# Later G products, an earlier x0 turn, regrouped ScalarE items, and a beginning with four single-tile units

### Which function is being tuned?

```python
e = jnp.stack([tbl_0[ids[:, 0]], ..., tbl_38[ids[:, 38]]], axis=1)    # 512 x 39 x 16
def _cin_layer(X0, Xi, W, b):                    # H = 128
    Wr = W.reshape(H, F0, Fi)
    return jnp.einsum('hjk,bjd,bkd->bhd', Wr, X0, Xi) + b[None, :, None]
Xi = X0 = e
for W, b in ((W0, b0), (W1, b1), (W2, b2)):
    Xi = _cin_layer(X0, Xi, W, b)
    res.append(Xi.sum(axis=2))
h = jnp.concatenate([jnp.concatenate(res, axis=1), dense_ctx], axis=1)    # 512 x 400
h = jnp.maximum(h @ W_top1 + b_top1, 0.0)
h = jnp.maximum(h @ W_top2 + b_top2, 0.0)
y = h @ W_top3
```

### Which lines change?

Units 2 and 3 are now single tiles like units 0 and 1, and tile 1 prepares one as well. 33 gathers go ahead of GpSimd's first sums instead of 40, and more follow in the first chunks. W1 arrives by two DMAs with a semaphore each. In the prologue VectorE and ScalarE take the parts of W1, of unit 0 and of unit 1 in another order, and TensorE issues selections among the products of layer 0, turns x0 last, and has more filler matmuls (`keep_clock`). In the body the G product moves from slot 8 to 9, the x0 turn from 36 to 35, the unit's turns and splits one and three slots later, and ScalarE's third group of a chunk from slot 6 to 5.

```diff
-UNITS = [(0, 1), (1, 1)] + [(t, 2) for t in range(2, TILES, 2)]
+UNITS = [(t, 1) for t in range(4)] + [(t, 2) for t in range(4, TILES, 2)]
-GROUPS = "ADDADDADAD"
+GROUPS = "ADDADADDAD"
-G_AT = 8
+G_AT = 9
-X0_AT = 36
+X0_AT = 35
-SPLIT_AT = [0, 3, 6, 9, 12]
-TURN_AT = [22, 31]
+SPLIT_AT = [3, 6, 9, 12, 15]
+TURN_AT = [23, 32]
-GATHERS_BEFORE = 40
-GATHERS_PER_CHUNK = [3] * 14 + [2, 3] * 25
-
-CLOCK_FIRST, CLOCK_BEFORE_TURNS, CLOCK_BEFORE_SUMS = 16, 12, 3
+GATHERS_BEFORE = 33
+GATHERS_PER_CHUNK = [4] * 3 + [3] * 16 + [2, 3] * 23
+
+CLOCK_FIRST, CLOCK_BEFORE_TURNS, CLOCK_BEFORE_SUMS, CLOCK_BEFORE_GROUPS = 16, 18, 3, 6
...
-    return unit_of(t + 2) if t % 2 == 0 and t + 2 < TILES else None
+    return unit_of(t + 2) if (t < 2 or t % 2 == 0) and t + 2 < TILES else None
...
-TURNS = [2, 1] + [2] * (len(UNITS) - 2)
+TURNS = [2, 1, 1, 1] + [2] * (len(UNITS) - 4)
...
-            sp.dma_start(w1_stage, w1).then_inc(w1_in, DMA_INC)
+            for half, arrived in zip(w1_halves, w1_in):
+                sp.dma_start(w1_stage[:, half], w1[:, half]).then_inc(arrived, DMA_INC)
...
ScalarE, prologue
-            act.wait_ge(w1_in, DMA_INC)
             for g in range(len(GROUPS)):
-                if g == 2:
+                if g % (len(GROUPS) // 2) == 0:
+                    act.wait_ge(w1_in[g // (len(GROUPS) // 2)], DMA_INC)
+                if g == 6:
                     high(0)
-                if g == 4:
+                if g == 8:
                     middle(0)
...
             for k in range(L0_TILES):
-                if k == LAST:
-                    keep_x0(0)
                 square_high(0, k)
                 square(0, k)
+            split_x1(0)
+            keep_x0(0)
             high(1)
-            split_x1(0)
             middle(1)
...
VectorE, prologue
+            low_weights(range(0, 4))
+            dve.wait_ge(const_in, CONSTANTS * DMA_INC)
+            spread_lanes(0)
+            low_weights(range(4, 5))
+            take_rest(0)
+            low_weights(range(5, 6))
+            low(0)
+            low_weights(range(6, 7))
             dve.wait_ge(turned, 2)
             nc.vector.tensor_copy(turned_columns(0, 1), turn_bank(0, 1, ring[1])).then_inc(first_parts, 1)
+            low_weights(range(7, 9))
             for k in range(L0_TILES):
                 l0_low(0, k)
-            spread_lanes(1)
+                if k == 2:
+                    low_weights(range(9, 10))
+                if k == LAST - 1:
+                    spread_lanes(1)
+            split_x1(0)
             take_rest(1)
-            split_x1(0)
             low(1)
...
TensorE, prologue
-            for k in range(LAST):
+            for k in range(3):
                 l0_select(0, k)
-            turn_x0(0)
             for k in range(L0_TILES):
...
-                if k == 1:
-                    l0_select(0, LAST)
+                if k + 3 < L0_TILES:
+                    l0_select(0, k + 3)
             l0_low(0, LAST)
+            turn_x0(0)
+            keep_clock(CLOCK_BEFORE_GROUPS)
```

More of the change, by code:

```diff
@@ L46, in unit_of @@
 def unit_of(t):
-    return t if t < 2 else t // 2 + 1
+    return t if t < 4 else t // 2 + 2
 FIRST_GATHER = [sum(map(gathers_of, range(u))) for u in range(len(UNITS))]
 ALL_GATHERS = sum(map(gathers_of, range(len(UNITS))))
-EMB_AT = [0, ALL_FIELDS // 4 * DIM] + [u % 2 * (ALL_FIELDS // 2 * DIM) for u in range(1, len(UNITS) - 1)]
+EMB_AT = [u * (ALL_FIELDS // 4 * DIM) for u in range(4)] + [u % 2 * (ALL_FIELDS // 2 * DIM) for u in range(4, len(UNITS))]
 EMB_COLUMNS = ALL_FIELDS * DIM
-REPLACES = [[], [], [], [0, 1]] + [[u - 2] for u in range(4, len(UNITS))]
+REPLACES = [[], [], [], [], [0, 1], [2, 3]] + [[u - 2] for u in range(6, len(UNITS))]
 PARTS = 3
@@ L122, in turns_at @@
         return 1, 0
-    return (unit_at(t), TURN_AT.index(s)) if s in TURN_AT and unit_at(t) is not None else None
-TURNS = [2, 1] + [2] * (len(UNITS) - 2)
+    u = unit_at(t)
+    return (u, TURN_AT.index(s)) if u is not None and s in TURN_AT[:TURNS[u]] else None
+TURNS = [2, 1, 1, 1] + [2] * (len(UNITS) - 4)
 def misc_order():
@@ L249, in build @@
         idx_ready = sem("idx_ready")
-        idx_in, w1_in, w0_in, w2_in, const_in = (sem(n) for n in ("idx_in", "w1_in", "w0_in", "w2_in", "const_in"))
+        idx_in, w0_in, w2_in, const_in = (sem(n) for n in ("idx_in", "w0_in", "w2_in", "const_in"))
+        w1_in = [sem(f"w1_in{n}") for n in range(2)]
+        w1_half = columns_of(len(GROUPS) // 2).start
+        w1_halves = [slice(0, w1_half), slice(w1_half, COLUMNS)]
         context_in, wt_in, y_out = (sem(n) for n in ("context_in", "wt_in", "y_out"))
@@ L628, in _, with low_weights @@
             nc.vector.tensor_copy(w0_high[second, LAST, :], w0_low[second, LAST, :].bitcast(F32)).then_inc(w0_low_ready, 1)
[L629 to L639, removed]
+            def low_weights(groups):
+                for g in groups:
+                    dve.wait_ge(w1_high_ready, g + 1)
+                    nc.vector.tensor_tensor(w1_low[:, columns_of(g)], w1_stage[:, columns_of(g)],
+                                            w1_high[:, columns_of(g)].bitcast(F32), ALU.subtract
+                                            ).then_inc(w1_low_ready, 1)
+            low_weights(range(0, 4))
[6 more added lines that the diff above has]
+            low_weights(range(6, 7))
             dve.wait_ge(turned, 2)
             nc.vector.tensor_copy(turned_columns(0, 1), turn_bank(0, 1, ring[1])).then_inc(first_parts, 1)
+            low_weights(range(7, 9))
             for k in range(L0_TILES):
                 l0_low(0, k)
-            spread_lanes(1)
+                if k == 2:
[3 more added lines that the diff above has]
+            split_x1(0)
             take_rest(1)
-            split_x1(0)
             low(1)
```

### Where does the old version spend its time?

How to read it: one execution, slowest core, us unless ns; L and a number is a source line. 1 busy time by engine, 2 the same in 40 slices (tenths; PEclk the granted TensorE clock), 3 DMA queues, 4 the chain that set the end, 5 groups by cost and what they waited for, 6 DMA issues and landing times.

```text
span 729.8 us, 11257 instructions
## 1 busy us (share of the span) xinstructions
PE 666.9 (91%) x3093; PEld 504.1 (69%) x3093; DVE 574.4 (79%) x1727; ACT 498.5 (68%) x1476; POOL 517.3 (71%) x485
## 2 busy tenths in 40 slices
PE   3766999989998999999998999999999999999998
PEld 2445677666776787767776787767777787776865
DVE  2627889978899848998999848998998948888820
ACT  2636677767867748777867748777868648787622
POOL 6775888987888748887888748887856526566630
PEclk9877999999999999999999999999999999999999
DMA  7220000000000000000000000000000200000000
GB/s 247 78 75 4 4 4 3 4 3 4 4 4 2 3 2 4 3 4 3 2 4 3 3 3 4 3 4 3 3 2 0 94 2 1 0 1 2 1 1 0
DMA packets 8776, 10.72 MB, mean 15 GB/s; under 512 B 3792, under 2 KB 7504, under 8 KB 8457
## 3 DMA queue, kind: packets, MB, share of 16 engines
q1 hardware_dynamic: 3593, 8.68, 3.5%
q0 software_dynamic: 5120, 1.32, 2.0%
HBM read 9.99 MB, written 0.00 MB: 14 GB/s over the span
## 4 chain that ended last, share of the span: by engine, by line
PE 58%; POOL 21%; DVE 9%; issue 7%; ACT 5%; DMA 0%; POOLq 0%; SPq 0%; DVEq 0%; ACTq 0%
PE bank L724 13%; PE bank L726 12%; PE bank L725 12%; POOL feat L346 11%; POOL sum_a L355 7%; DVE sum_d L613 6%; PE bank L747 5%; PE bank L739 4%; ACT products L451 4%; PE bank L692 2%; PE bank L699 2%; PE bank L700 2%; POOL sum_half L355 2%; PE bank L706 2%; DVE z_low L581 1%
## 5 line engine op out<-in xcount | busy, mean ns | idle before, releaser
L613 DVE SCALAR_TENSOR_TENSOR sum_d<-bank,x0T,sum_d 128x128 f32<-128x128 f32 x1280 | 347.0, 339 | 22.1 <-PE bank L726 20.7
L451 ACT ACTIVATE products<-bank,x0T 128x128 f32<-128x128 f32 x768 | 222.4, 385 | 145.9 <-PE bank L726 143.7
L724 PE MATMUL bank<-w_high,x_high 128*128 128x512 f32 (+1 forms) x640 | 279.7, 437 | 22.0 <-DVE sum_d L613 19.2
L725 PE MATMUL bank<-w_low,x_high 128*128 128x512 f32 (+1 forms) x640 | 249.4, 390 | 0.0
L726 PE MATMUL bank<-w_high,x_low 128*128 128x512 f32 (+1 forms) x640 | 249.3, 390 | 0.0
L346 POOL DMA_INDIRECT feat<-in_tables,idx x160 | 172.8, 1080 | 34.7 <-issue 20.7
L355 POOL TENSOR_TENSOR sum_a<-products 128x512 f32<-128x512 f32 x64 | 86.4, 1350 | 105.8 <-ACT products L451 105.6
L724 PEld LDWEIGHTS bank<-w_high,x_high 128*128 128x128 f32 x640 | 122.4, 191 | 52.1 <-DVE sum_d L613 16.7
L725 PEld LDWEIGHTS bank<-w_low,x_high 128*128 128x128 f32 x640 | 122.2, 191 | 24.8 <-issue 0.2
L726 PEld LDWEIGHTS bank<-w_high,x_low 128*128 128x128 f32 x640 | 121.5, 190 | 25.3
L613 DVE SCALAR_TENSOR_TENSOR sum_d<-bank,x0T,first_products 128x128 f32<-128x128 f32 x256 | 72.0, 342 | 59.4 <-ACT first_products L451 32.6
(11 more groups left out here) (67 smaller groups left out, 550.2 us busy)
## 6 DMA issues: line engine op xcount, KB each, us to landing
feat<-in_tables,idx POOLq DMA_INDIRECT x160, 2.4
G<-in_w SPq DMA_DIRECT2D x1, 2496.0 KB, 9.4
w_sb<-in_w SPq DMA_DIRECT2D x1, 2496.0 KB, 9.9
feat<-in_wt SPq DMA_DIRECT2D x1, 768.0 KB, 4.6
feat<-in_wt SPq DMA_DIRECT2D x1, 512.0 KB, 6.0
G<-in_w0a SPq DMA_DIRECT2D x1, 448.0 KB, 3.4
G<-in_w0b SPq DMA_DIRECT2D x1, 448.0 KB, 4.1
G<-in_selections SPq DMA_DIRECT2D x1, 438.3 KB, 5.1
```

What stands on the lines that cost most here:

```text
L451: last = nc.scalar.activation(dst[:, at + i * HID:at + (i + 1) * HID], src[:, i * HID:(i + 1) * HID], ACT.Copy, scale=x0_column(t, c, j))
L613: nc.vector.scalar_tensor_tensor(sum_d[:, n % 2, at], src[:, at], x0_column(t, c, j), so_far, ALU.mult, ALU.add).then_inc(d_done, 1)
L724: mm(dst, x1_high[:, t % 2, at], w1_high[:, cols], start=True, stop=False)
L725: mm(dst, x1_high[:, t % 2, at], w1_low[:, cols], start=False, stop=False)
```

### How long did it take before?

| | us |
|---|---|
| median of 3 runs (lowest, highest) | 730.33 (729.03, 731.37) |
| the profiled execution | 731.59 |
| its span | 729.8 |
| TensorE matmul busy | 666.9 (91%) |
| VectorE busy | 574.4 (79%) |
| GpSimd busy | 517.3 (71%) |
| ScalarE busy | 498.5 (68%) |

### What was predicted before the run?

The prediction took data (gathers) to bound the first 60 us and TensorE, busy 95%, to bound the time after 70 us. It summed 730.3 - 12 (beginning) - 9 (body) = 709 us, range 701 to 719.

### Did it help?

Change in run time: -3.7%.

The changed kernel takes 703.11 us (median of 3 runs, 702.39 to 705.07) against 730.33 us before: ratio 0.9634, 95% interval 0.9595 to 0.9673. It is 27.2 us faster; 21 us were forecast. The profiled span is 703.3 us against 729.8 us.

A forecast was written before the change was run, and what follows sets the result against it.

The forecast's parts named there:

- The body's term: After 70 us, TensorE's idle time ahead of the G product, sums and turns: 9 of 21 us taken as gain.
- the waits ahead of the G product: Body, 17.9 us: the 11.4 us for ScalarE's x0 copy and most of the 6.5 us for GpSimd's x2T should end.
- the discount: Body: VectorE, busy 92% without layer-2 products, makes waits for its sums grow, so only 9 of 21 us are taken.
- The beginning's term: First 60 us: gather wait removed, groups begun earlier, some half clock gone, less an added unit; 12 us taken.
- The wait for gathers: Unit 2's first split: 30 gathers needed instead of 40, ending TensorE's 8.9 us wait; VectorE had waited 15.35 us.
- The added unit: Beginning: one more unit from the single-tile units, claimed to give back about 1 us.
- the way to a slower kernel: First chunks: GpSimd overfilled, gathers late at tile 2, VectorE waits for first_products each chunk; 734 us; slower 0.03.
- turn to its sums near 48 us: Beginning: with 33 leading gathers, GpSimd was to turn to its sums near 48 us.
- half clock after 60.5 us: Beginning: part of TensorE's half-clock stretch after 60.5 us was to go, about 2 us.

### Why the prediction's total came close while both of its parts were mis-sized

**The total.** The forecast was 709 us, 12 us from the beginning and 9 us from the body. 703.11 us were measured. Run apart, the changed beginning alone took 724.63 us (4.9 us gained) and the four changed constants of the body alone 710.52 us (19.0 us gained). The beginning was put 7.1 us too high and the body 10.0 us too low, and the two errors offset each other: that the total came near is in part luck.

**The main cause** is the G product (TensorE's one matmul on GpSimd's x2T in each chunk) one slot later. With that constant alone changed the kernel took 714.74 us, 14.8 of the 27.2 us. Each chunk has one G product, and the groups behind it in TensorE's stream wait with it: where it stood 2.59 us for x2T, until 61.67 us, the next group began at 62.08 us. Two things were late for slot 8: GpSimd's x2T, in 11 chunks, and ScalarE's copy of x0, which must leave the shared bank first, in each of 14 tiles. Between 62 and 700 us TensorE's idle time fell from 31.7 to 17.2 us, and that ahead of the G product from 17.9 to 3.3 us. With only the x0 turn one slot earlier the kernel took 722.92 us against 730.04 us for the kernel before, so the copy is about 7.1 us of it.

**The body's term, 9 of 21 us.** The forecast was that the waits ahead of the G product would end, and that was right. The step that failed is the discount, that VectorE, busy 92%, would turn the freed time into waits for its sums. In the changed kernel that wait was 9.0 us against 10.3 us, and new waits for VectorE's z_low and z_high came to 2.8 us, so VectorE took back some 1 to 2 us and not 12. VectorE had idle time in which it waited for TensorE itself (45.2 us in 52 waits between 62 and 700 us), and that went down as TensorE ran on (31.5 us in 48 waits between 45 and 680 us, the same stretch of the changed kernel). With the four constants of the body alone VectorE was busy for 542.9 of 610 us (70 to 680 us), where it had been busy for 527.4 us. A high busy share was no limit here, since part of the rest were waits for the engine that got faster.

**The beginning's term, 12 us.** The wait for gathers ended as foreseen (15.35 to 2.48 us), TensorE's wait of 8.91 us with it, and the groups began 3.55 us earlier (1 to 2 us were forecast). With the beginning alone changed, the lead at the start of tile 1 was 11.6 us, close to the 12. It did not last, as two costs were mis-sized. The added unit, one more set of gathered rows for VectorE to spread and split, was put at 1 us. It lies in tile 1, which prepared nothing before, and in the changed kernel that tile went from 35.98 to 41.17 us; the same kind of unit added once more, in tile 3, where nothing waited for GpSimd, took that tile from 35.32 to 40.37 us and the kernel to 708.54 us. The other cost is the wait for GpSimd, which the prediction named only as a part of the way to a slower kernel and left out of its sum. It had GpSimd turn to its sums near 48 us; it did so at 49.66 us, with four gathers inside the chunk, and TensorE waited 2.59 us for its x2T. With the beginning alone changed that wait was 6.3 us up to 125 us against 1.6 us before, and 3.0 us of it lie inside tile 1, so the two costs overlap there. Tile 2 then gave back 3.5 us, a part of the lead went later, and 4.9 us were left by the medians. With the units, gathers and splits alone, and the prologue as before, the kernel took 727.96 us, 1.5 us gained; the prologue's new order, with its filler matmuls, is worth the other 3.3 us.

The sum also had about 2 us for TensorE's half clock after 60.5 us. Little of that can have come: the granted clock was 0.50 from 60.5 to about 65 us before, and in the changed kernel it was 0.50 again from 62.0 to 66.0 us, behind the new wait. The prediction's way to a slower kernel had gathers arrive late at tile 2 and VectorE wait for first_products in each chunk. Neither appeared: VectorE's only wait for gathers after 45 us is the one of 2.48 us, and its waits for first_products went from 32.6 to 28.0 us.

**What stays open.** Tile 2 took 44.0 us before, 43.6 us with the later G product alone, 42.4 us with the earlier x0 turn alone, 39.9 us after, and 38.0 us with all four constants. In the first two of these the granted clock was at half for some 4 us of the tile (153.5 to 157.5 us before), behind a wait of 1.80 us for VectorE's sums. With the earlier x0 turn alone that wait was there and the clock stayed at 1.00; with all four constants the longest such wait in the tile was 0.3 us. Whether ScalarE's moved group or the later turns took it away was not tried. Nor was the later place of the splits, behind which two of the runs lose some 2 us of their lead between tiles 3 and 15.

### What carries over to other kernels?

A product that depends on two other engines, and stands once a chunk in the instruction stream of the engine that sets the time, is a good first candidate for a move by one slot. Read the idle time ahead of that one line. Here much of what ended there was gained: 14.8 us for 14.6 us with the later G product, and 7.1 us for 11.4 us with the earlier x0 turn. Don't discount it by the busy share of an engine whose idle time is a wait for the one being freed. In a prologue, count what a removed wait hands on to the next engine in line. Work that is added into a tile should be compared with the free time of the fullest engine there, and not only with its cost to the bounding engine: here 5.17 us of VectorE time cost 5.05 us.

### What did the runs show of the hardware?

VectorE's operations with two inputs in SBUF take longer where GpSimd adds at the same time. In the changed kernel (timeline):

```profile
57.95 2.09 DVE L586 TENSOR_TENSOR z_low<-z,z_high 128x512 fp32r<-128x512 f32 x1
58.19 1.29 POOL L360 TENSOR_TENSOR sum_a<-sum_a,sum_d 128x512 f32<-128x512 f32 x1
...
63.01 0.95 POOL L351 DMA_INDIRECT feat<-in_tables,idx  x1
...
63.30 0.68 DVE L586 TENSOR_TENSOR z_low<-z,z_high 128x512 fp32r<-128x512 f32 x1
```

The same operation takes 0.68 us beside the issue of a gather and 2.09 us beside an addition. The splits of a unit behave alike: 0.81 to 0.85 us each ahead of GpSimd's first sum, and 1.36, 2.29 and 1.52 us in tile 3 of the run with one more pair of single tiles. So the three splits came to 5.17 us there and not to some 2.5 us.

The Trainium skill, in "SBUF — State Buffer", section "Who interferes with whom", says that a VectorE instruction with two SBUF inputs contends with a GpSimd instruction that reads SBUF, as the second input comes through a read interface that the two share. The trace agrees in direction (0.68 against 2.09 us); no run here took GpSimd's additions away, so the link is read from the overlap alone.
